# A graph network's convolution step in a new order on every engine, with the last layer's weights centred on the chip

## The diff under test

The step's monolithic functions are split into small ones, and each of the two rounds gets an order of its own on VectorE, ScalarE, TensorE and the SyncE queue. The weights and biases that lead into the two output layernorms (`wpair[2]`, `braw[2]`, `wqs[2]`, `wkv[2]`, columns of the last layer) have the mean over their output features subtracted on the chip, so each product's rows have mean zero; `x1d` has mean zero already. The layernorms of `out` for nodes without edges and of the last attention layer then have no sum and no subtraction: the residual add writes `xc` directly. The layernorms of `x1d` and of the rows in round 1 keep theirs.

```diff
+            for w, lo, hi, cols in ((wpair[2], 0, D, slice(0, D)), (wpair[2], D, 2 * D, slice(D, 2 * D)), (braw[2], 0, D + 1, slice(0, D)),
+                                    (wqs[2], 0, D + 1, slice(D, 2 * D)), (wkv[2], 0, D + DE + 1, slice(D, 2 * D))):
+                order(v.tensor_reduce(wmean[lo:hi, :], w[lo:hi, cols], AX, ALU.add))
+                order(v.tensor_scalar(wmean[lo:hi, :], wmean[lo:hi, :], -1.0 / D, None, ALU.mult))
+                order(v.tensor_scalar(w[lo:hi, cols], w[lo:hi, cols], wmean[lo:hi, 0:1], None, ALU.add))
...
# VectorE: the output layernorm of the dense part (lag 3)
-                    v.wait_ge(S["d_mm2"], o.n)
-                    v.tensor_tensor(flat(yd[1]), flat(x1d[o.q]), mmd[2][:, 0:HC], ALU.add).then_inc(S["d_res"], 1)
...
-                    ln_sum(*lb, yd[1][:, :, :])
-                    ln_subtract(*lb, yd[1][:, :, :])
+            def out_residual(o):
+                if o.dense:
+                    v.wait_ge(S["d_mm2"], o.n)
+                    need(v, LS["LB"]["LB_out"], o.n - 1)
+                    v.tensor_tensor(flat(lnb["lnb"]["xc"]), flat(x1d[o.q]), mmd[2][:, 0:HC], ALU.add).then_inc(S["d_res"], 1)
...
# VectorE: the order of a step. Before, both rounds: dense_in, message, x1_sum, message_carry, x1_subtract,
# residual, make_t2(p1), out sum, out subtract, make_t1(p0), add_up, x1_invert, x1_scale, out_spread, rows_in,
# row_scale(p1), row_y, row_sum, row_subtract (p0; these four in round 1), out_invert, out_scale
+            def gc_step_first(r, i, j):
+                s, p0, p1, o = (Step(r, i, j, lag) for lag in range(4))
+                dense_in(s)
+                out_residual(o)
+                x1_sum(s)
+                message(s)
+                message_carry(s)
+                x1_subtract(s)
+                make_t2(p1)
+                add_up(s)
+                make_t1(p0)
+                rows_in(s)
+                out_spread(o)
+                x1_invert(s)
+                x1_scale(s)
+                out_invert(o)
+                out_scale(o)
+            def gc_step_second(r, i, j):
+                s, p0, p1, o = (Step(r, i, j, lag) for lag in range(4))
+                message(s)
+                message_carry(s)
+                dense_in(s)
+                make_t2(p1)
+                x1_sum(s)
+                out_residual(o)
+                x1_subtract(s)
+                add_up(s)
+                make_t1(p0)
+                row_invert(p1)
+                out_spread(o)
+                rows_in(s)
+                row_scale(p1)
+                x1_invert(s)
+                row_y(p0)
+                out_invert(o)
+                x1_scale(s)
+                row_sum(p0)
+                out_scale(o)
+                row_subtract(p0)
...
# TensorE. Before, both rounds: turn t2, turn t1, turn x1, multiply(p1, 2), turn rows, multiply(p0, 1), multiply(s, 0), multiply rows
+            def gc_step_first(r, i, j):
+                turn_t2(p1)
+                turn_t1(p0)
+                turn_rows(s)
+                multiply_dense(p1, 2, S["d_res"])
+                turn_x1(s)
+                multiply_dense(p0, 1, S["d_pre1"])
+                multiply_dense(s, 0, S["d_pre0"])
+                multiply_rows(s)
+            def gc_step_second(r, i, j):
+                turn_t1(p0)
+                turn_t2(p1)
+                turn_rows(s)
+                multiply_dense(p0, 1, S["d_pre1"])
+                turn_x1(s)
+                multiply_dense(p1, 2, S["d_res"])
+                multiply_dense(s, 0, S["d_pre0"])
+                multiply_rows(s)
...
# ScalarE. Before, both rounds: dense_neg(p1, 1), x1_squares, dense_neg(p0, 0), mask, x1_std, gc_relu, dense_turned(p1, 2),
# out_square, dense_turned(p0, 1), row_std, out_std, dense_turned(s, 0), rows turned, row_squares
+            def gc_step_first(r, i, j):
+                gc_mask(s)
+                out_square(o)
+                dense_neg(p0, 0)
+                x1_squares(s)
+                dense_turned(p1, 2)
+                x1_std(s)
+                out_std(o)
+                rows_turned(s)
+                dense_turned(p0, 1)
+                gc_relu(p0)
+                dense_turned(s, 0)
+                dense_neg(p0, 1)
+            def gc_step_second(r, i, j):
+                gc_mask(s)
+                row_squares(p1)
+                row_std(p1)
+                dense_neg(p0, 0)
+                out_square(o)
+                x1_squares(s)
+                gc_relu(p0)
+                x1_std(s)
+                out_std(o)
+                dense_turned(p0, 1)
+                rows_turned(s)
+                dense_turned(p1, 2)
+                dense_neg(p0, 1)
+                dense_turned(s, 0)
...
# SyncE queue
-                dense_stores(r, i, j, lambda: agg_store(s))
-                row_stores(Step(r, i, j, 1 + r))
-                if not (s.fixed and i == QUADS - 1 and j == 3):
-                    gc_load_xd(Step(r, i, j, -1))
+                store_t2(p1)
+                agg_store(s)
+                store_t1(p0)
+                if r == 1:
+                    row_stores(p1)
+                    if not (s.fixed and i == QUADS - 1 and j == 3):
+                        gc_load_xd(Step(r, i, j, -1))
+                store_x1(s)
+                store_out(o)
+                if r == 0:
+                    row_stores(p0)
...
# VectorE, last attention layer
-                    v.tensor_tensor(u3[:, :, :], u2[:, :, :], fj(x1b[b]), ALU.add).then_inc(S["t_y"], 1)
-                    v.wait_ge(S["t_y"], self.c + 1)
-                    ln_centre(LS["LE"], k, lnb["lne"], "LE", u3[:, :, :])
+                    need(v, LS["LE"]["LE_out"], k - 1)
+                    v.tensor_tensor(lnb["lne"]["xc"][:, :, :], u2[:, :, :], fj(x1b[b]), ALU.add).then_inc(S["t_y"], 1)
```

More of the change, by code:

```diff
@@ L188, in gnn_kernel @@
         eps_t = sb("eps_t", [P, 1])
+        wmean = sb("wmean", [P, 1])
         mask8 = [sb(f"mask8_{d}", [P, CH, SL]) for d in range(2)]
@@ L409, in dense_store, with store_x1, store_t1, store_t2 @@
                 sp.dma_start(rows(table, 0, NPAD)[:, bass.ds(s.g * HC, HC)], flat(buf)).then_inc(done, 16)
[L411 to L424, removed]
+            def store_x1(s):
+                if s.dense:
+                    dense_store(s, tab[0], x1d[s.q], LS["LA"]["LA_out"], st_x1[s.q])
+            def store_t1(s):
+                if s.dense:
+                    dense_store(s, tab[1], t1d[s.b], S["d_pre0"], ld["st_t1"][s.b])
+            def store_t2(s):
+                if s.dense:
+                    dense_store(s, tab[2], t2d[s.b], S["d_pre1"], ld["st_t2"][s.b])
+            def store_out(s):
+                if s.dense:
+                    dense_store(s, out, od[s.b], LS["LB"]["LB_out"], ld["st_od"][s.b])
             def row_stores(s):
@@ L466, in _ @@
             for j in range(3):
-                dense_stores(2, 0, j)
+                s, p0, p1, o = (Step(2, 0, j, lag) for lag in range(4))
+                store_t2(p1)
+                store_t1(p0)
+                store_out(o)
             def t_load_rows(l, i, j):
@@ L765, in turn_dense, with turn_x1, turn_t1, turn_t2 @@
                     pair_transposes(trd[k], lambda t, w: src_t[:, t:t + w, :].rearrange("p t f -> p (t f)"), S[f"d_tr{k}"])
+            def turn_x1(s):
+                turn_dense(s, 0, x1d[s.q], LS["LA"]["LA_out"])
+            def turn_t1(s):
+                turn_dense(s, 1, t1d[s.b], S["d_pre0"])
+            def turn_t2(s):
+                turn_dense(s, 2, t2d[s.b], S["d_pre1"])
             def multiply_dense(s, k, read):
@@ L771, in multiply_dense, with turn_rows, multiply_rows @@
                     pair_products(mmd[k], nT[k], k, S[f"d_mm{k}"])
-            def gc_step(r, i, j, edges=True):
+            def turn_rows(s):
+                pe.wait_ge(S["gc_z"], s.n)
+                need(pe, S["gc_zTc"], s.n - 1)
+                pair_transposes(trz, lambda t, w: u1[:, t:t + w, :].rearrange("p t f -> p (t f)"), S["gc_zT"])
+            def multiply_rows(s):
+                pe.wait_ge(S["gc_zTc"], s.n)
+                need(pe, S["gc_relu"], s.n - 1)
+                pair_products(mmz, zT, 3 + s.r, S["gc_mm"])
@@ new lines, in gc_step_second @@
+            def gc_step_second(r, i, j):
+                s, p0, p1 = (Step(r, i, j, lag) for lag in range(3))
+                turn_t1(p0)
[6 more added lines that the diff above has]
+                multiply_rows(s)
+            quads(pe, 0, gc_step_first)
+            fix(0)
+            quads(pe, 1, gc_step_second)
@@ L799, in t_turn @@
+            fix(1)
+            for j in range(2):
+                p0, p1 = (Step(2, 0, j, lag) for lag in (1, 2))
+                turn_t2(p1)
+                turn_t1(p0)
+                multiply_dense(p0, 1, S["d_pre1"])
+                multiply_dense(p1, 2, S["d_res"])
             def t_turn(l, i, b):
@@ L843, in ln_squares_summed, with squares_summed @@
```

(194 more changed lines are left out.)

30 lines of the change are left out of this document (6 added, 24 removed).

## What the kernel has to compute

```python
def _graph_conv(x, src, dst, out_norm_src, in_norm_dst, W, b):
    xn = x * out_norm_src[:, None]
    msg = xn[src]
    agg = jax.ops.segment_sum(msg, dst, num_segments=N_NODES)
    agg = agg * in_norm_dst[:, None]
    return agg @ W + b

def _transformer_conv(x, src, dst, eattr, Wq, bq, Wk, bk, Wv, bv, We, Ws, bs, H, C, concat):
    ...
    out = jax.ops.segment_sum(a[..., None] * vj, dst, num_segments=n)
    out = out.reshape(n, H * C) if concat else jnp.mean(out, axis=1)
    return out + x @ Ws + bs
...
x = _layernorm(x + _L0_gnn_ref(x, src, dst, W1, b1, W2, b2), axis=-1)       # two _graph_conv with relu
x = _layernorm(x + _L1_gnn_ref(x, edge_attr_32, edge_index, ...), axis=-1)   # three _transformer_conv
```

## The kernel as it stood

| what | value |
|---|---|
| median of three runs | 4509.52 us |
| the profiled execution's own time | 4518.91 us |
| its span in the profile | 4516.8 us |
| busy: PE / DVE / ACT / POOL | 62% / 72% / 49% / 69% |
| mean granted TensorE clock | 0.644 |

### One profiled run, no edit

One profiled execution on the slowest core, in us unless ns is written; L12 is line 12 of the kernel. 1 busy time (PEld: TensorE's weight loads), 2 busy tenths in 40 slices (PEclk: granted clock), 3 DMA queues, 4 the chain that ended last, 5 costly groups with the idle time before them and its releaser, 6 DMA issues.

```text
span 4516.8 us, 70793 instructions
## 1 busy us (share of the span) xinstructions
PE 2821.3 (62%) x14011; PEld 2332.4 (52%) x14011; DVE 3251.8 (72%) x7557; ACT 2216.9 (49%) x7192; POOL 3106.7 (69%) x2791
## 2 busy tenths in 40 slices
PE   7991005888877888886667775777854444444442
PEld 2330004777766677675666664677744443444332
DVE  8996015888878999997778887788875555555554
ACT  6881004666556666664444442444424444444443
POOL 8885467666646555553777775777757777777774
PEclk9995556877776666666766655655555555555555
DMA  4449975555544554453444443444432222222221
GB/s 82 75 81 64 65 98 142 172 155 170 162 143 149 161 163 159 160 161 117 124 119 129 129 127 91 128 130 131 130 101 80 71 80 80 80 72 78 80 80 38
DMA packets 528078, 514.66 MB, mean 114 GB/s; under 512 B 276930, under 2 KB 419057, under 8 KB 527986
## 3 DMA queue, kind: packets, MB, share of 16 engines
q1 hardware_dynamic: 338738, 422.65, 30.5%
q0 software_dynamic: 88720, 89.48, 10.9%
q10 hardware_dynamic: 100528, 1.64, 4.4%
HBM read 218.37 MB, written 324.76 MB: 120 GB/s over the span
## 4 chain that ended last, share of the span: by engine, by line
POOL 24%; issue 24%; PE 10%; DVE 6%; DMA 3%; ACT 2%; POOLq 1%; DVEq 0%; ACTq 0%; SPq 0%
POOL gs L573 19%; POOL out L650 6%; PE ps L757 5%; PE ps L749 3%; DMA gs<-tab,gi 3%; ACT degrees_or_dense L845 1%; PE ps L754 1%; PE ps L741 1%; DVE msgF L1404 1%; POOLq L573 0%; DVE lne_sum L1062 0%; DVE degrees_or_dense L1066 0%; DVE nodes_or_dense L1081 0%; DVE aux_or_rows L1372 0%; ACT degrees_or_dense L839 0%
## 5 line engine op out<-in xcount | busy, mean ns | idle before, releaser
L573 POOL DMA_INDIRECT gs<-tab,gi x1176 | 1345.0, 1144 | 389.1 <-issue 362.2
L757 PEld LDWEIGHTS ps<-wpair,degrees_or_dense 128*128 128x128 f32 (+1 forms) x3584 | 690.9, 254 | 91.9 <-issue 45.9
L749 PE MATMUL ps<-ident,gs 128*128 128x128 f32 (+1 forms) x672 | 167.8, 399 | 900.7 <-DMA gs<-tab,gi 900.3
L757 PE MATMUL ps<-wpair,degrees_or_dense 128*128 128x128 f32 (+1 forms) x3584 | 722.5, 347 | 0.0
L573 POOL DMA_INDIRECT gs<-tab_h,gi x392 | 429.7, 1096 | 284.9 <-DVE msgF L1404 172.8
L573 POOL DMA_INDIRECT x1b<-in_x,stage_i x392 | 467.8, 1193 | 213.0 <-issue 128.5
L845 ACT ACTIVATE degrees_or_dense<-degrees_or_dense 128x64 f32<-128x64 f32 x1568 | 377.3, 243 | 458.5 <-DVE degrees_or_dense L1066 456.8
L749 PEld LDWEIGHTS ps<-ident,gs 128*128 128x128 f32 (+1 forms) x672 | 103.4, 191 | 958.1 <-issue 957.7
L573 POOL DMA_INDIRECT gs<-ext,stage_i x392 | 422.5, 1078 | 200.2 <-issue 121.3
L650 POOL DMA_INDIRECT out<-aux_or_rows,gi x392 | 413.3, 1054 | 135.8 <-issue 118.5
L741 PE MATMUL ps<-wkv,kvin 97*128 97x128 f32 x2352 | 504.0, 401 | 0.1
(11 more groups left out here) (279 smaller groups left out, 6060.1 us busy)
## 6 DMA issues: line engine op xcount, KB each, us to landing
tab<-nodes_or_dense SPq DMA_DIRECT2D x336, 224.0 KB, 2.7
agg_blk<-aggF SPq DMA_DIRECT2D x280, 256.0 KB
hd_blk<-hd SPq DMA_DIRECT2D x168, 256.0 KB
tab<-aux_or_rows SPq DMA_DIRECT2D x168, 224.0 KB
hrow<-tab SPq DMA_DIRECT2D x168, 224.0 KB
ext<-in_x SPq DMA_DIRECT2D x56, 448.0 KB
xin<-in_x SPq DMA_DIRECT2D x112, 224.0 KB
out<-ehots_or_sums_and_output SPq DMA_DIRECT2D x112, 224.0 KB, 2.0
```

Of the source, the lines that this page charges most:

```text
L573: pool.indirect_dma_start(out=to(c % 2, t)[:, 0:width], out_offset=None, in_=table, in_offset=bass.IndirectOffsetOnAxis(ap=idx[:, c * T + ...
L749: m = pe.transpose(to[0:w * D, t // 2 * P:(t // 2 + 1) * P], tiles(t, w), ident[:, :])
L757: m = pe.matmul(to[:, t * D:t * D + w], lhs[0:w, t // 2 * P:(t // 2 + 1) * P], wpair[k][0:w, 0:w], start=False, stop=t + 2 >= T, skip_grou ...
```

## On the chip

Run time went down by 4.2%.

| | before | after |
|---|---|---|
| median | 4508.17 us (4 runs) | 4319.4 us (4 runs, 4315.27 to 4327.5) |
| ratio | | 0.9579, 95% interval 0.9555 to 0.9603 |
| profiled execution: span / its own time | 4516.8 / 4518.91 us | 4314.4 / 4316.45 us |
| round 0 (its first gather to that of round 1) | 658.9 us | 575.8 us |
| round 1 (to the first gather of the attention layers) | 764.4 us | 663.9 us |

The kernel is 189 us faster by the medians. The two rounds give 83.1 and 100.5 us, the attention layers 2.5 us. Those 16.3 us are not the change's.

The account below looks back on a forecast made before the run. The prediction took VectorE as the second round's nearest limit and an engine handover cycle in the first; 4509.5 - 62 (second round) - 45 (first) - 4 (drained steps) = about 4398 us, range 4320 to 4460.

Parts of the forecast that it names:

- What bounds the second round: Second round: VectorE, 11.6 us a step, is the nearest limit; removing layernorm work drops it to 10.4, level with TensorE's 10.5.
- The share of the order: Second round: 1.1 us a step from VectorE's shorter queue and only a little from the new order, 62 us together.
- The sizes of the rounds: First round 0.8 us a step, 45 us; second round 62 us, from 1.1 us a step and a little more.
- What comes next: Both rounds: with all waits removed, steps could come down to TensorE's 9.5 and 10.5 us, 235 us, near 4275.
- The clock: TensorE in whole steps: already busy 12.85 of 12.85 us at clock 0.60; a denser program may be granted less clock.
- The last attention layer: Last layer: VectorE loses 1.24 us a chunk, but GpSimd issues gathers and scatters nearly without a gap, so no gain.
- the centring of the weights: Opening: the weight centring, fifteen small operations, lies under the gathers there.
- the work that was to bring 107 of the 111 us: Both rounds: output layernorm's sum and subtraction off VectorE, 1.24 us a step; terms 62 and 45 us, drained steps 4.
- The other side: Both rounds: VectorE or TensorE waits for late work, clock falls towards 0.5; 45 us more, 4555 us; slower 0.06.

## Afterwards

### Why the prediction was wrong

The main cause of the 189 us: the old step was held by waits that run in a ring through VectorE, ScalarE and TensorE, and the new orders, as a set, open it far enough that VectorE's own work counts; only then does the layernorm work taken off by centring the weights bring time. The four combinations show it: the old kernel took 4508.17 us, with the centring alone 4509.02, with the new orders alone 4434.16, with both 4319.4. The parts bring -1 and 74 us by themselves and 189 together.

- *What bounds the second round.* The prediction took VectorE, busy 651.48 of 720.00 us, for the nearest limit, and 1.1 us a step from its shorter queue and a little from the order. With the removal in the old orders the kernel took 4509.02 us against 4508.17: nothing. VectorE's `make_t1`, the PReLU behind the first dense layer, needs its negative part from ScalarE (`dense_neg`), and VectorE's wait for it grew by 1.1 us a step, from 8.0 to 60.6 us in 600 us of round 1, the second round. A share of 90% was no proof of a limit, since part of that work lay where the engine would have waited. This step failed.
- *The share of the order.* "A little" was 74 us alone, and it is what made the centring worth 115 us on top. The term was mis-sized.
- *The sizes of the rounds.* Forecast were 45 and 62 us; measured were 83.1 and 100.5. Both were given to the removed work, which alone brought neither. The median, 4319.4 us, lies 0.6 us under the range of 4320 to 4460.
- *What comes next.* The prediction put the floor at TensorE's time of before, 9.5 and 10.5 us a step. TensorE's time is no constant: it fell to 8.2 and 8.6 us, as the granted clock rose from 0.76 to 0.86 and from 0.66 to 0.81. The next limit is GpSimd's gathers, seven of 1.27 us with 0.3 us between, 11.1 us a step in round 1. In round 0 seven of 1.09 us with their gaps come to 9.7 of the 9.8 us of a step, by the trace alone. With one of the seven left out in round 1 the changed kernel took 4289.8 us, 30 less; the same edit to the kernel before changed nothing (4504.49 us).
- *The clock.* The prediction feared less clock for a denser program. In round 1 the traces show the other sign: 0.66 before, with 2812 matmuls in 720 us; 0.72 with the new orders alone, 2769 in 650 us; 0.81 after, with 2813 in 623 us; 0.51 with ScalarE's old order in the changed kernel, 2756 in 1100 us. In round 0 one pair goes the feared way: 0.76 before, with 2828 in 635 us, and 0.73 with the new orders alone, 2727 in 590 us; after it was 0.86, with 2775 in 548 us. These are means between the two levels of 1.2 and 2.4 GHz. The Trainium skill, in "TensorE: Matmul & The Clock Gate", Part 1, says "activity releases the throttle"; round 1 agrees with it by these numbers, the pair of 0.76 and 0.73 in round 0 does not. How much of the 189 us is waits and how much is the clock that came with them was not separated; what each would be worth alone stays open.
- *Where it was right.* The last attention layer gave nothing for its 63 us less of VectorE (2.5 us from the start of the attention layers to the end), and the centring of the weights lies hidden in the opening (round 0 began at 679.5 us with it, at 681.4 and 681.8 us in two kernels without). The direction was right, but with luck: the work that was to bring 107 of the 111 us brought none by itself, and it was the orders, put at "a little", that let it count.
- *The other side.* It was put at 45 us, for an order that makes an engine wait for work that comes late. The mechanism exists and is larger: with only VectorE's and the queue's new order the kernel took 5081.63 us, with only TensorE's 4831.93, and with all but ScalarE's 4981.46, at a clock of 0.51 to 0.57 in round 1. In that last case the scan waited 87.9 us in 490 us of round 0 for a mask which ScalarE's old order makes behind its squares.

The ring is read from the chain of waits of the kernel before, where round 1 was 47% TensorE's lines and 6% ScalarE's squares. It goes from x1's subtraction on VectorE to ScalarE's squares and `dense_neg`, back to VectorE (`make_t1`, the scan, x1's scaling), and to TensorE's turn of x1 and the products behind it. From TensorE it comes back through ScalarE's queue: the square of `out` (L839) stands there behind the copy of a turned tile (L928, L929), and VectorE's sum of the squares (L1075) stands ahead of the rows, the next message and x1's subtraction. In the chain from 1400 to 2000 us each of these handovers between the engines stands 23 times in 47 steps, so one turn of the ring takes two steps; ScalarE hands back to VectorE 11 times at `dense_neg` and 12 times only behind it in its queue, at the root of x1's variance (L850). One return from TensorE:

```profile
1617.20 1.06 PE ps L749 x4
...
1618.66 0.26 ACT degrees_or_dense L929
1618.92 0.49 ACT degrees_or_dense L839
...
1619.43 0.04 DVE lnb_ss L1075
```

The new ScalarE order takes that square ahead of the copies. With the new orders alone (4434.16 us) the chain of 600 us of round 1 has no handover to or from ScalarE: 18 go from VectorE to TensorE, 17 from TensorE back to VectorE's residual add. No run exchanged this alone, so which of the exchanges is needed stays open, and for round 0 the trace has no such chain.

### What to carry to other kernels

Before work is taken off a busy engine, look at the instruction behind it: if that one waits for another engine, or nearly does (0.35 us here), the removed work turns into the wait. Static orders of engines that hand work to each other in a ring are one object: judge them as a set, and do not expect a part of a good set to give a part of its gain. Look for the next limit at the engine that waits for the stage (GpSimd here), and not only at a TensorE time measured at a low clock. Its old durations are a lower bound: seven gathers of 1.00 us with gaps of 0.3 are 9.1 us, and in the denser step they took 11.1.

### What the runs showed of the hardware

An indirect gather can cost GpSimd more when VectorE works beside it. Its mean in round 1 went from 1096 to 1270 ns with the change, while VectorE's busy share stayed at 90 and 89%; in the changed kernel with ScalarE's old order, VectorE busy 50%, it was 1012 ns. Gathers with no VectorE instruction beside them took 0.99 to 1.04 us (19 after, 173 in that slower kernel). What VectorE does matters: after, the 47 gathers with x1's sum (a reduction of one tile) beside them for half a microsecond or more took 0.99 to 1.00 us, the 55 with the scan (two tiles) 1.76 us on average. Two neighbouring gathers, one of 2.33 us beside a scan and `make_t1` and one of 1.77 us beside a two-input multiply:

```profile
1583.61 2.33 POOL L585 DMA_INDIRECT gs<-tab_h,gi  x1 [0.30 <-issue]
1583.92 1.21 DVE L1530 TENSOR_TENSOR_SCAN aggF<-maskF,msgF 128x512 f32<-128x512 f32 x1
1585.06 0.65 DVE L1457 SCALAR_TENSOR_TENSOR nodes_or_dense<-degrees_or_dense,slope,ps 128x448 f32<-128x448 f32 x1
...
1586.22 0.96 DVE L1536 TENSOR_TENSOR aux_or_rows<-aggF,inn 128x448 f32<-128x448 f32 x1
1586.24 1.77 POOL L585 DMA_INDIRECT gs<-tab_h,gi  x1 [0.30 <-issue]
```

In the opening of the kernel before the same instruction takes 1.35 us as long as VectorE makes its one-hot tiles, which it does until 353 us, and 1.00 us right behind them:

```profile
350.80 1.35 POOL L573 DMA_INDIRECT x1b<-in_x,stage_i  x1 [0.31 <-issue]
352.46 1.26 POOL L573 DMA_INDIRECT x1b<-in_x,stage_i  x1 [0.30 <-issue]
354.03 1.00 POOL L573 DMA_INDIRECT x1b<-in_x,stage_i  x1 [0.30 <-issue]
```

The Trainium skill, in "GPSIMD Engine Reference", section 8, says that GpSimd shares its SBUF interfaces with VectorE, with contention for VectorE's instructions that have two SBUF inputs or use a 2-port mode. The 1.00 us beside the sum and the 1.76 us beside the scan fit that, but in the kernel with ScalarE's old order the 53 gathers beside the same scan took only 1.06 us on average. The transfers were denser after too (DMA share 0.60 against 0.50), and no run here changed VectorE's instructions alone, so the cause is not shown.
